# Token embedding in quarters, merged key products, and expert-stage steps moved between engines, in an eight-core fusion block

### What is the reference?

```python
h = tok(x, W)                       # rfft patches @ W.T -> (2, 1024, 64)
h = concat([h, txt], axis=1)        # (2, 1152, 64)
h = h + attn(layernorm(h))          # linear attention
h = h + ffn(layernorm(h))           # causal attention + 8 experts, top 2

def attn(x):                        # b, n, c
    q, k, v = split(x @ W_qkv + b_qkv); q -= mean(q); k -= mean(k)
    k2 = l2norm(k*k / (sum(k*k, 2) + 1e-7), axis=-2)     # over the tokens
    q2 = l2norm(q*q / (sum(q*q, 2) + 1e-7), axis=-1)
    return (v + q2 @ (k2.T @ v) / sqrt(N)) @ W_out + b_out

def ffn(x):
    ... x = x + causal_attention(rmsnorm(x, ln1_w)) @ wo.T
    flat = rmsnorm(x, ln2_w)
    weights = top2(softmax(flat @ router_w.T))
    for e in range(8):
        out += weights[:, e] * ((silu(flat @ w1[e].T) * (flat @ w3[e].T)) @ w2[e].T)
    return x + out
```

### Which lines change?

X comes in four quarters, each made into two tiles of tokens by products of half the width. The sums over the keys take 9 products of 67 x 128 (the tokens' weights stand in two new columns of `XN`) where 18 products stood; the norm of the keys is then picked out by a further small product, and its maximum and root come behind that. The second norm's weights, which eight VectorE operations multiplied into the experts' weights, are multiplied onto the tokens (`XL`). The rounded copy of `H` is made by ScalarE (`b_hi`). The last two pairs of experts are added from PSUM by VectorE, the first two by GpSimd in a sum of their own (`R2`). The table of silu is loaded by an instruction of its own, ahead of the last `w_fT`. The order is a new one, with 64 products of zeros in `keep` where 91 stood.

```diff
-XCH = 2
+XCH = 4
+DIRECT = PAIRS - 2
+            sp.dma_start(X[:, 2], x[2]).then_inc(z["s_x2"], 16)
+            sp.dma_start(X[:, 3], x[3]).then_inc(z["s_x3"], 16)
...
             def high(i):
-                ac.wait_ge(z["w_ln2"], i + 1)
+                if i == 0:
+                    ac.wait_ge(z["s_exp"], 32)
                 ac.activation(part(WH), part(WR), ACT.Copy).then_inc(z["w_hi"], 1)
...
+            def b_hi(n):
+                ac.wait_ge(z["b_h1"], n + 1)
+                ac.activation(HNL[:, tiles(n), 0, :], H[:, tiles(n), :], ACT.Copy).then_inc(z["b_hi"], 1)
+            def silu_set(_):
+                ac.preload_act_table(ACT.Silu)
...
-            def scale(i):
-                part = WR[:, WCOLS // SPLITS * i:WCOLS // SPLITS * (i + 1)]
-                if i == 0:
-                    ve.wait_ge(z["s_exp"], 32)
-                ve.tensor_scalar(part, part, WR[:, WCOLS:WCOLS + 1], None, ALU.mult).then_inc(z["w_ln2"], 1)
...
             def a_stats(n):
-                ve.wait_ge(z["h_copied"], (1, 2, 2)[n])
+                ve.wait_ge(z["h_copied"], (2, 3, 4)[n])
...
             def kv_sum(_):
                 ve.wait_ge(z["a_kv"], NG)
-                acc = bank[banks["kv"]]
-                ve.tensor_scalar(kst[:, 0:1], acc[0:C, C:C + 1], 1e-24, None, ALU.max).then_inc(z["p_c"], 1)
-                ve.tensor_copy(KXT[:, :], acc[0:C + 1, 0:C]).then_inc(z["p_kvT"], 1)
+                ve.tensor_copy(KXT[:, :], bank[banks["kv"]][0:C + 3, 0:2 * C]).then_inc(z["p_kvT"], 1)
+            def k_max(_):
+                ve.wait_ge(z["p_n"], 1)
+                ve.tensor_scalar(kst[:, 0:1], bank[banks["kv_out", 0][0]][0:C, C:C + 1], 1e-24, None, ALU.max).then_inc(z["p_c"], 1)
...
-                ve.tensor_tensor(HNL[:, tiles(n), 0, :], h, mixed, ALU.add)
                 ve.tensor_tensor(h, h, mixed, ALU.add).then_inc(z["b_h1"], 1)
...
             def b_hl(n):
-                ve.wait_ge(z["b_h1"], n + 1)
+                ve.wait_ge(z["b_hi"], n + 1)
...
+                ve.tensor_tensor(XL[:, n, :], x2, ln2_row, ALU.mult).then_inc(z["w_xl"], 1)
...
-                if v < PAIRS - 1:
+                if v < DIRECT:
                     ve.tensor_tensor(YW[:, v], y, bc(WA[:, :, 2 * v:2 * v + 2], [OG, NG, 2, C]), ALU.mult).then_inc(z["m_yw"], 1)
                     return
-                ve.wait_ge(z["m_tr"], 2 * PAIRS - 2)
-                last_pair(0).then_inc(z["m_yw"], 1)
+                if v == DIRECT:
+                    ve.wait_ge(z["r_init"], NG)
+                else:
+                    ve.wait_ge(z["m_j"], 1)
+                onto(v, 0).then_inc(z["m_p"], 1)
+            def weight2(v):
+                ve.wait_ge(z["m_y"], 3 * v + 3)
+                ve.wait_ge(z["m_p"], v - DIRECT + 1)
+                onto(v, 1).then_inc(z["m_end" if v == PAIRS - 1 else "m_yw"], 1)
+            def join(_):
+                ve.wait_ge(z["m_tr"], 2 * DIRECT - 1)
+                ve.wait_ge(z["m_yw"], PAIRS - 1)
+                ve.tensor_tensor(R[:, :, :], R[:, :, :], R2[:, :, :], ALU.add).then_inc(z["m_j"], 1)
...
-                pe.wait_ge((z["s_x0"], z["s_x1"])[b], 16)
+                pe.wait_ge((z["s_x0"], z["s_x1"], z["s_x2"], z["s_x3"])[b], 16)
...
-                    pe.matmul(acc[0:C + 1, 0:C], XN[:, t, :], K2R[:, t, :], start=(t == 0), stop=(t == TILES - 1), skip_group_check=True)
-                    rr = st[:, n, 45 + 2 * r + 1:45 + 2 * r + 2]
-                    ins = pe.matmul(acc[0:C, C:C + 1], QK4[:, t, 1, :], rr, start=False, stop=(t == TILES - 1), skip_group_check=True)
+                    ins = pe.matmul(acc[0:C + 3, 0:2 * C], XN[:, t, :], QK4[:, t, 1:3, :].rearrange("p a c -> p (a c)"), start=(t == 0), stop=(t == TILES - 1))
...
             def kv_out(_):
-                pe.matmul(take(banks["kv_out", 0][0], ("p_kvoS", 1))[0:C, 0:C], KXT[:, :], WVO[:, :], start=True, stop=True).then_inc(z["p_kvo"], 1)
+                pe.matmul(dst[0:C, 0:C], KXT[0:C + 1, C:2 * C], WVO[:, :], start=True, stop=True)
+                pe.matmul(dst[0:C, C:C + 1], KXT[:, 0:C], ident[0:C + 3, C + 2:C + 3], start=True, stop=True).then_inc(z["p_n"], 1)
```

Of the new ORDER, the stages of the tokens and those around `b_hi`:

```diff
+    a_kr.0 a_kr.1 prep_id.0 keep.0.9 a_kr.2 tap.0 a_q2.0 a_q2.1 tap2.0 tap.1 tok_copy.0 keep.1.1 tap.2 tap2.1 tap2.2 tok_turn.0 tok_turn.1 prep_qk.0 a_stats.0
+    wvo.0 tap.3 tap2.3 tok_turn.2 tok_turn.3 wvo_copy.0 a_norm.0 tok_copy.1 tok_copy.2 a_turn.0 a_stats.1 a_stats.2 a_qk.0 keep.2.8 tok_place.0 tok_place.1
...
+    b_turn.0 a_end.1 a_end.2 b_mix.2 b_projk.0 b_hi.0 prep_ffn.0 b_rq.0 b_h1.0 high.0 high.1 high.2 b_projq.0 b_hl.0 b_turn.1 b_hT.0 keep.5.9 b_h1.1 b_stats.0
```

More of the change, by code:

```diff
@@ L84 @@
 K_CEN = K_MASK + 2 * P
-K_COLS = K_CEN + P
+K_LN2 = K_CEN + P
+K_COLS = K_LN2 + C
 def chunk(c):
@@ L110 @@
[L110 to L113, removed]
@@ L122 @@
[L122 to L125, removed]
@@ new lines @@
+    b_stats.1 b_h1.2 b_hqT.0 b_hl.1 b_turn.2 b_projk.1 b_hl.2 b_rr.0 b_hi.1 b_hi.2 a_bias.1 b_rqc.0 b_rr.1 b_rq.1 b_rq.2 b_qs.0 b_projk.2 a_bias.2 b_stats.2
+    b_ropek.0 b_rqc.1 b_hT.1 b_rr.2 b_hqT.1 b_rqc.2 b_projq.1 b_projq.2 b_hqT.2 b_va.0 b_turnq.0 b_hT.2 b_qs.1 b_turnk.0 b_qs.2 low.0 low.1 b_tab.0 b_putq.0
+    keep.6.6 keep.7.1 b_ropek.1 b_ropek.2 b_turnk.1 b_tab.1 max.0.0 max.1.0 max.2.0 row_max.0.0 b_turnq.1 b_putk.0 b_putk.1 high.3 high.4 b_turnk.2 max.3.0
+    keep.8.2 b_ropeq.0 row_max.1.0 row_max.2.0 b_putq.1 b_putk.2 b_turnq.2 max.4.0 max.4.1 row_turn.0 b_va.1 b_putq.2 row_put.0 row_split.0 max.5.0 row_max.3.0
@@ new lines @@
+    row_max.4.0 row_max.4.1 row_max.5.0 own_rs.0 max.5.1 row_max.5.1 max.6.0 score.0.0 score.0.1 score.0.2 exp.0.0 exp.0.1 max.6.1 exp.0.2 weigh.0.0 weigh.0.1
+    weigh.0.2 row_turn.1 y_copy.0 max.7.0 max.7.1 row_split.1 max.8.0 b_va.2 b_tab.2 row_put.1 score.1.0 score.1.1 row_max.6.0 row_max.6.1 row_max.7.0 score.1.2
+    row_max.7.1 high.5 b_ropeq.1 b_ropeq.2 score.1.3 score.1.4 exp.1.0 exp.1.1 max.8.1 max.8.2 score.1.5 exp.1.2 weigh.1.0 exp.1.3 exp.1.4 exp.1.5 weigh.1.1
+    weigh.1.2 weigh.1.3 weigh.1.4 weigh.1.5 row_max.8.0 row_max.8.1 row_max.8.2 row_turn.2 high.6 own_d.0 w_out.0 row_split.2 score.2.0 y_copy.1 row_put.2
@@ new lines @@
+    exp.2.0 score.2.1 w_x2.0 score.2.2 exp.2.1 low.2 score.2.3 score.2.4 score.2.5 exp.2.2 exp.2.3 score.2.6 score.2.7 score.2.8 w_out.1 exp.2.4 exp.2.5 exp.2.6
+    exp.2.7 weigh.2.0 weigh.2.1 weigh.2.2 weigh.2.3 weigh.2.4 w_x2.1 exp.2.8 w_rs.0 weigh.2.5 w_rs.1 weigh.2.6 weigh.2.7 weigh.2.8 y_copy.2 w_norm.0 high.7
+    w_norm.1 w_out.2 w_ft.0 keep.9.4 w_ft.1 keep.10.4 w_route.0 w_route.1 keep.11.3 w_fT.0 w_x2.2 w_fT.1 w_rs.2 keep.12.4 early.0 early.1 early.2 w_top.0
+    w_norm.2 silu_set.0 w_top.1 w_ft.2 w_fT.2 hidden.0 hidden.1 silu.0 silu.1 w_best.0 hidden.2 hidden.3 silu.2 hidden.4 low.3 low.4 low.5 low.6 gate.0 silu.3
@@ new lines @@
+    silu.4 w_route.2 gate.1 gate.2 hidden.5 hidden.6 gate.3 hidden.7 silu.5 silu.6 combine.0 gate.4 w_top.2 low.7 gate.5 gate.6 hidden.8 w_exp.0 hidden.9
+    w_best.1 w_best.2 silu.7 silu.8 silu.9 gate.7 combine.1 gate.8 combine.2 combine.3 hidden.10 weight.0 weight.1 combine.4 combine.5 combine.6 w_exp.1
+    combine.7 combine.8 gate.9 gate.10 weight.2 w_exp.2 silu.10 weight2.2 hidden.11 gate.11 r_init.0 r_init.1 add.0 r_init.2 join.0 combine.9 weight.3
+    combine.10 weight2.3 silu.11 combine.11 add.1
@@ L155, in plan @@
         if kind == "combine" and n % 3 == 0:
-            banks["pair", n // 3] = hold(item, ("weight", n // 3))
-            if n // 3 == PAIRS - 1:
-                banks["last", 0] = hold(item, ("weight2", 0))
+            v = n // 3
+            banks["pair", v] = hold(item, ("weight2" if v == DIRECT else "weight", v))
+            if v == PAIRS - 1:
+                banks["last", 0] = hold(item, ("weight2", v))
         for i in user:
@@ L187, in build @@
         masks = cst[:, K_MASK:K_CEN]
-        centre = cst[0:C, K_CEN:K_COLS]
-        WR = sb("WR", [P, WCOLS + 1])
+        centre = cst[0:C, K_CEN:K_LN2]
+        ln2_row = cst[0:OG, K_LN2:K_COLS]
+        WR = sb("WR", [P, WCOLS])
         WH = sb("WH", [P, WCOLS], F32R)
@@ L211, in build @@
         st = sb("st", [P, NG, 64])
-        XN = sb("XN", [P, TILES, C + 1])
+        XN = sb("XN", [P, TILES, C + 3])
         XT = sb("XT", [P, NG, GW])
         QK2 = sb("QK2", [P, TILES, 2, C + 1])
-        QK4 = sb("QK4", [P, TILES, 2, C])
-        K2R = sb("K2R", [P, TILES, C])
+        QK4 = sb("QK4", [P, TILES, 3, C])
         Q2 = sb("Q2", [P, TILES, C])
-        KXT = sb("KXT", [C + 1, C])
+        KXT = sb("KXT", [C + 3, 2 * C])
         kst = sb("kst", [C, 4])
@@ L250, in build @@
         SQ = sb("SQ", [OG, NG, C])
+        XL = sb("XL", [OG, NG, C])
         FL = sb("FL", [OG, NG, 2, C], F32R)
@@ L262, in build @@
         HH = sb("HH", [HIDP, CHUNKS, OT])
-        YW = sb("YW", [OG, PAIRS - 1, NG, 2, C])
+        YW = sb("YW", [OG, DIRECT, NG, 2, C])
+        R2 = sb("R2", [OG, NG, C])
         R = sb("R", [OG, NG, C])
```

(64 more changed lines are left out.)

37 lines of the change are left out of this document (13 added, 24 removed).

### What did one profiled run look like?

How to read it: one execution, slowest core, us unless ns; L and a number is a source line. 1 busy time by engine, 2 the same in 40 slices (tenths; PEclk the granted TensorE clock), 3 DMA queues, 4 the chain that set the end, 5 groups by cost and what they waited for, 6 DMA issues and landing times.

```text
span 82.0 us, 1930 instructions; the slowest of 8 cores (79.7 to 82.0 us)
## 1 busy us (share of the span) xinstructions
PE 73.6 (90%) x671; PEld 57.7 (70%) x671; DVE 53.9 (66%) x247; ACT 41.7 (51%) x105; POOL 34.7 (42%) x68
## 2 busy tenths in 40 slices
PE   3998199998999999999998999999998999999940
PEld 1327165554678987889987777777777889999930
DVE  0002000326998996699999999959458599899660
ACT  2300000114697548446876697999964594712200
POOL 7970000000002477301786929984024970706820
PEclk9999858999999999999999999999999999999998
DMA  0799999999643100000100000010000000000001
GB/s 21 90 324 280 314 295 270 210 190 216 139 116 138 42 12 0 0 0 0 31 13 0 4 4 0 12 24 0 12 0 0 0 0 0 8 0 0 0 0 36
DMA packets 2231, 5.75 MB, mean 70 GB/s; under 512 B 1117, under 2 KB 1470, under 8 KB 1838
## 3 DMA queue, kind: packets, MB, share of 16 engines
q1 hardware_dynamic: 2222, 5.63, 27.2%
HBM read 5.41 MB, written 0.07 MB: 67 GB/s over the span
## 4 chain that ended last, share of the span: by engine, by line
PE 36%; DVE 28%; DMA 10%; ACT 8%; POOL 7%; issue 6%; SPq 1%; POOLq 1%; DVEq 0%
DMA X<-in_x 10%; PE bank L885 9%; PE bank L1055 4%; PE bank L1019 4%; POOL R L431 4%; PE bank L1038 3%; ACT PR L536 3%; DVE BN L619 3%; PE bank L853 3%; DVE XN L635 2%; POOL RL L421 2%; DVE MV L622 2%; PE bank L922 2%; DVE HH L793 2%; PE bank L933 2%
## 5 line engine op out<-in xcount | busy, mean ns | idle before, releaser
L885 PE MATMUL bank<-X,G 128*64 128x256 f32 x64 | 9.2, 439 | 2.0 <-DMA X<-in_x 2.0
L371 POOL TENSOR_TENSOR K2R<-QK,st 128x192 f32<-128x192 f32 x3 | 1.5, 506 | 21.5 <-DVE st L644 21.4
L359 POOL TENSOR_TENSOR WL<-WR,WH 128x341 fp32r<-128x341 f32 x8 | 7.1, 911 | 5.0 <-ACT WH L455 5.0
L885 PEld LDWEIGHTS bank<-X,G 128*64 128x64 f32 x64 | 5.1, 158 | 4.7 <-issue 3.3
L557 ACT ACTIVATE SI<-bank,bias 114x288 f32<-114x288 f32 (+1 forms) x12 | 5.5, 503 | 5.4 <-PE bank L1085 5.3
L1085 PE MATMUL bank<-FT,WH 128*114 128x288 f32 (+5 forms) x30 | 8.1, 301 | 0.2 <-ACT SI L557 0.2
L536 ACT ACTIVATE PR<-bank,bias 128x384 f32<-128x384 f32 (+2 forms) x18 | 7.8, 540 | 0.7 <-PE bank L1038 0.6
L853 PE MATMUL bank<-zeros 128*128 128x128 bf16 x91 | 8.2, 221 | 0.0
L1128 PE MATMUL bank<-W,HH 114*96 114x64 f32 (+2 forms) x78 | 7.8, 253 | 0.0
L1085 PE MATMUL bank<-FT,WL 128*114 128x288 f32 (+5 forms) x30 | 7.6, 282 | 0.0
L1128 PEld LDWEIGHTS bank<-W,HH 114*96 114x96 f32 (+1 forms) x78 | 7.5, 164 | 0.0
(11 more groups left out here) (177 smaller groups left out, 183.9 us busy)
## 6 DMA issues: line engine op xcount, KB each, us to landing
X<-in_x SPq DMA_DIRECT2D x2, 1088.0 KB, 10.0
WR<-in_w_exp SPq DMA_DIRECT2D x2, 682.2 KB, 16.7
W<-in_w SPq DMA_DIRECT2D x1, 684.0 KB
cst<-in_consts SPq DMA_DIRECT2D x1, 388.0 KB, 13.2
Wt<-in_w_tok SPq DMA_DIRECT2D x1, 315.0 KB
small<-in_w_late SPq DMA_DIRECT2D x1, 121.2 KB, 11.0
small<-in_w_early SPq DMA_DIRECT2D x1, 81.5 KB
HO<-H SPq DMA_DIRECT2D x3, 24.0 KB, 1.9
```

Of the source, the lines that this page charges most:

```text
L359: po.tensor_tensor(part(WL), part(WR), part(WH), ALU.subtract).then_inc(z["w_split"], 1)
L885: ins = pe.matmul(dst[C * h:C * h + C, 0:half * NPATCH], G[:, i, :], X[:, b, q, half * h:half * h + half, j:j + NPATCH], start=(i == 0), s ...
```

### How fast was the old version?

| what | value |
|---|---|
| median of 3 runs | 84.09 us (83.43 to 97.29) |
| the profiled execution: its own time, its span | 83.81 us, 82.0 us |
| cores' spans | 79.7 to 82.0 us |
| busy TensorE (PE) / VectorE (DVE) / ScalarE (ACT) / GpSimd (POOL) | 73.6 / 53.9 / 41.7 / 34.7 us |
| granted PE clock, 10 to 14 us / 14 to 78 us | 0.63 / 1.00 |
| DVE busy, 34 to 50 us | 15.25 us |
| X loads: each half, median from issue to landing | 1088 KB, 10.0 us |
| first half of X: in the chain of waits | from 1.67 us, 8.20 us long |
| transfer rate over the slices of 2.05 us from 4.1 to 14.35 us | 324, 280, 314, 295, 270 GB/s |
| last piece of work before the store / span | DVE, ends at 79.97 us / 82.0 us |

### What was predicted before the run?

Bounds: tokens up to 20 us (TensorE's wait for half of X, then a slow clock), and VectorE from 34 to 50 us. Sum: 84.0 - 3.0 - 0.7 - 0.4 - 0.1 + 0.5 = 80.3 us, between 78.5 and 82.3.

### What happened to the run time?

Faster: a run takes 3.6% less time than it did.

The changed kernel took 82.09 us in the median of 4 executions (80.52 to 84.90), the kernel before 84.27 us beside it. The ratio is 0.964 (95% interval 0.957 to 0.971), so 3.0 us of 84.27 are gone. In some executions cores ran at a lower granted clock; the ratio leaves the executions that this made longer out, so it is not the quotient of the two medians. The profiled execution of the changed kernel took 82.91 us and its page shows core 7, which stands apart (81.1 us, where most cores have 77); core 0 is read here, whose granted clock was 1.000 before and after.

The account below looks back on a forecast made before the run.

Parts of the forecast that it names:

- the front: Up to 20 us: products start 1.65 us earlier, a slow clock's 1.5 us goes; 3.0 us less in all.
- the middle: VectorE loses 3.2 us of scaling, TensorE 2.5 us of products and 27 zeros; after rounding and root waits, 0.7 us less.
- The slow clock: TensorE's granted clock of 0.63 from 10 to 14 us should go, with almost no idle time before the products: 1.5 us.
- Half-wide products: Token products of half width don't become bound by weight loads: 37 ns per load against some 59 ns per product.
- unseen costs: Costs of the new order that the prediction couldn't see: 0.5 us back.
- The silu table: Its 1.28 us load right ahead of silu moves forward, delaying the last tokens' transpose a little: 0.4 us less.
- The end: Stays with TensorE's last products; GpSimd's shorter sum gives 0.1 us.

### Why was the prediction right in direction and size, and where its steps missed?

The forecast was 80.3 us for a kernel of 84.0, 3.7 us less; measured were 3.6% less, 3.0 us. The likeliest value was 0.7 us too optimistic in the saving, and the range held. In part that is luck: the front gave some 1.5 us less than was forecast and the middle some 1.2 us more than its two terms together, and these errors cancelled.

**The main cause of the gain.** Two parts of similar size, in medians over cores with a full clock. The tokens are ready 1.48 us earlier (the last tile normalised at 21.09 instead of 22.57 us), and the linear attention stage behind them takes 7.42 instead of 9.28 us, 1.86 less. What lies behind both is no quicker: up to the last product of the experts' stage it takes 0.28 us more in sum. With X loaded in two halves again and all else as changed, the cores took 79.1 instead of 77.25 us, so the quarters carry the first part. The second part needed two cuts at once. In the kernel before TensorE's queue filled the stage (9.18 us busy in 9.30), with VectorE's chain close behind. The old kernel without its scalings of the experts' weights kept a stage of 9.23 us; the new one with 18 key products and 22 products of zeros back, but no scalings, took 9.66 us. The new one with four multiplications back on VectorE took 8.73 us; it had the 22 products of zeros too, but they ran while TensorE waited. Only fewer products on TensorE together with fewer operations on VectorE gave 7.42. How much of TensorE's part is the merged key products and how much the zeros left out was not separated.

**The front was to give 3.0 us and gave about 1.5 on cores at full clock.** This term was mis-sized. The prediction took the kernel before from core 7: a start at 10.00 us and 3.40 us for the first 16 products at a clock of 0.63. But only cores 1 and 7 of the 8 showed that clock. The others began at 9.14 to 9.86 us at full clock. Held against core 7 before, whose last tile was normalised at 24.20 us, the front did give 3.1; held against the others, 1.5, and only this was kept, as the slow stretch came back further behind (next paragraph). The start after is 8.71 us in the median, not 8.35, and the last token products end at 17.27 us, not at the forecast 16.6. On the undisturbed cores (mean clock at least 0.985) that is TensorE's own work, the first transposes (0.44 us) among it: from the first to the last of these products it has no idle time but waits of at most 0.88 us for a later quarter, and at most 0.13 us for the unit matrix that the transposes need. On core 7 that matrix, which comes behind X, landed at 16.48 us instead of 14.1 to 14.7, and TensorE waited 1.78 us for it. With the slow stretch told of next, this core ended at 81.1 us:

```profile
16.53 0.44 PE L921 MATMUL bank<-cst,hfm 128*128 128x128 f32 x2 [1.78 <-DMA cst<-in_eye]
```

**The slow clock was to go.** At 10 to 14 us it did: no core of the changed kernel's profiled execution shows it there. That the clock then stays up is the step that failed. The same loss appeared later, on two of the eight cores, in the expert stage. Core 5, from 62 to 67 us:

```profile
62.00:67.00 5.00, 5.00 (x31) 5.00 (x31) 3.96 (x17) 2.71 (x6) 2.22 (x4) 0.68 0.00 0
```

Its last `w_fT` to last `combine` took 15.1 us, where undisturbed cores took 13.7. As the slowest core is what counts, a change can move this loss without removing it. Just ahead of it TensorE idles 0.65 us on every core, waiting for the copy behind ScalarE's table load. In the traces of the changed kernel and the three variants of it that ran at full clock up to there, 7 of 32 cores fell to 0.50 within 1.6 us behind that wait; in those of the old kernel and its two variants, which have no such wait, none of 24. That points at the table's new place, but no run put the table back alone. Filling the old kernel's first wait with 24 products of zeros left no core of 32 with a mean clock of 0.98 or less, where 14 of 56 had one without; the time was 0.8% less (interval -0.1% to 1.7%), which is not clear of the noise.

**Half-wide products were not to become bound by weight loads.** Right: 48 records took 2.84 us, 59 ns each, as worked out.

**The middle was to give 0.7 us net, rounding and root paid, less 0.5 us of unseen costs. It gave 1.41 (1.86 and 0.67 us less, 1.12 more).** The 1.86 us are the linear attention stage. The prediction added up busy times (3.2 us of scaling, 2.5 us of one-column products, 27 zeros) and discounted them because it could not say which engine ended the waits. The stage's own rows tell: the time from VectorE's last normalisation to its last operation for the queries' norms (`a_n2`) went from 7.71 to 5.22 us on core 0; 1.67 us of the difference are scalings and 0.77 us a pair of operations moved behind it. The cost forecast for the root of the key norm was right in kind: on core 0 the operation that writes the mixed weights (`WMIX`) is begun 1.63 us behind the end of the copy of the key sums, where it was 0.76.

**Costs that the prediction couldn't see, 0.5 us.** The stretch from the last `b_h1` (the addition that makes the transformer block's input) to the last row maximum of its causal attention is 1.12 us longer, 0.58 of it ahead of the first product for the maxima, where the rounding went through ScalarE, and 0.54 behind that product. VectorE's wait for it on core 0:

```profile
29.91 0.36 DVE L692 TENSOR_TENSOR HNL<-H,HNL 128x192 fp32r<-128x192 f32 x1 [0.43 <-ACT HNL L514]
```

The 0.67 us gained just ahead, where an addition on VectorE fell away, pay for part of that. No run took this part by itself, so neither the share of the rounding nor that of the new order is shown.

**The silu table was to give 0.4 us and gave at most 0.2.** The stretch from the last `w_fT` (the copy of the last tokens' transpose) to the last `combine` (the last product of the experts' stage) is 0.33 us shorter, and the stretch up to `w_fT` is 0.16 us longer, with the load ahead of it. This was not isolated, and the slow stretches that may hang on it would cost 1.4 us where they fall. The load took 1.28 us in both places; the Trainium skill, "ScalarE: Activation LUTs", section "What ACT_TABLE_LOAD costs", states 1283 ns, and the trace agrees. **The end** was to give 0.1 us: from the last `combine` to the end of the span it is 3.1 us after and 3.2 before.

### What carries over to other kernels?

Where two engines are both nearly full in a stage, a cut on one of them can measure as nothing (0.05 us here for 1.67 us of VectorE's work in the stage); look at both busy times in the stretch and cut both. Take the reference for a front's gain from a core without disturbance, add up what TensorE itself has to do behind the first product, and ask what lands behind the transfer that was split: on one core of eight it was the next wait. And look where an operation that waits for a late transfer comes to stand when other changes make its chain earlier: the scalings waited for nothing in the old order; put back into the new one they waited 1.28 us for the weights, and the kernel took 96.93 us, most of that by a lower clock whose cause is only in part known.

### What did the runs show of the hardware that was not expected?

- With the scalings back on VectorE, an idle time of TensorE of 2.84 us on core 0 (after 1.3 us busy in the 4 us from 22 us) was followed by a granted clock of 0.50, the 1.2 GHz level, from 26 to 50 us, although TensorE was busy for 23.86 of those 24 us. The slow stretches seen in the kernel before and in the changed one cost about 1.5 us each; here core 0 took 90.6 us instead of 76.9.
- The clock also fell with TensorE fully busy: with 18 key products of 64 columns and one column and no zeros between them it was at 0.50 from 30 to 50 us on all eight cores traced, and all 32 cores of the four executions had a mean clock of 0.72 to 0.85. With 12 and 10 products of zeros between the groups, which nobody reads, 28 of 32 cores stayed above 0.86. Whether the zeros did that is open, as in the traced execution without them the clock was down to 0.81 at 13 to 15 us, before these products began.
- Where the old kernel's first wait was filled with zeros no core of the traced execution showed the slow stretch at 10 to 14 us. But in the changed kernel with X in halves no core showed it either, though TensorE waited 0.96 to 2.13 us ahead of the first product. A wait there makes the slow stretch possible, not certain.
